# A graph message kernel: the scatter of messages runs over four-block segments instead of all 25 blocks

## The diff under test

The blocks are put into seven segments of four (192 columns each; the last has three unused blocks). During set-up the kernel finds, for each pass, the highest and the lowest source in the lists, and from these the first segment and the number of segments that the pass touches, packed into one word of `pass_row`. In a pass, VectorE and TensorE load that word into registers and loop over the touched segments alone. A segment has a half PSUM bank. VectorE's wait for the buffer `spread[r]` is now against a register, as a pass adds as many counts as it has segments; the mask `hot_m` is made after the spread product instead of ahead of the message.

```diff
     TB = 11
     ST = CW // U
     PT = (QC - 1) * ST
-    BACK = 2
     DUMMY = (0, 0, 1, 1)
     NTAB = EMB + H
     NCH = NB * H
-    SEG = [(5, 0, 9), (6, 9, 17), (7, 17, 25)]
+    SB, NSEG = 4, -(-NB // 4)
+    SW = SB * H
+    KB = -(-LISTC // P)
     COUNT_BANK = (0, 1)
 
     rec_dram = nc.dram_tensor("hidden_table", (P * ROWP, REC), F32).ap()
...
         adapt_junk = low_part(EMB)
         msg = low_part(H)
         hot_m = [low_part(P) for _ in range(2)]
-        spread = [low_part(NCH).rearrange("p (b h) -> p b h", b=NB) for _ in range(2)]
+        spread = [low_part(NSEG * SW).rearrange("p (b h) -> p b h", h=H) for _ in range(2)]
+        pass_row = low_part(KB * P + 2).bitcast(I32)[:1]
         assert used[0] <= ROOM
         used[0] = low_mark
 
...
 
         def bk(b, lo, hi, rows=P):
             return psum[:rows, b * 512 + lo:b * 512 + hi]
+
+        def seg_bank(g, n):
+
+            lo = 4 * 512 + g * 256
+            return psum[:, lo:lo + n] if isinstance(g, int) else psum[:, bass.ds(lo, n)]
 
         def two_banks(b):
             return psum[:, b * 512:(b + 2) * 512].rearrange("p (k c) -> p k c", k=2)[:, :, :TILES // 2]
...
 
         def first_of(t0, m):
             return nc.s_assert_within(t0 + m * VIS, 0, CODES - VIS, skip_runtime_bounds_check_because="a range ends at most VIS - 1 tiles past the last tile")
+
+        def pass_range(eng, t, u):
+
+            word = eng.value_load(pass_row[0:1, bass.ds(t * U + u, 1)], min_val=8, max_val=8 * NSEG + NSEG - 1)
+            return eng.snap(word % 8, min_val=0, max_val=NSEG - 1), eng.snap(word // 8, min_val=1, max_val=NSEG)
+
+        def seg_of(g0, q):
+            return nc.s_assert_within(g0 + q, 0, NSEG - 1, skip_runtime_bounds_check_because="a range of segments ends at the last one")
 
         def cols_of(a, w, n):
             return a[:, w * n:(w + 1) * n] if isinstance(w, int) else a[:, bass.ds(w * n, n)]
...
                 mm = pe.transpose(bk(1, h * P, (h + 1) * P, 1), packed[:, h:h + 1], ident[:, :])
             mm.then_inc(ranges_turned, 1)
             pe.wait_ge(tables_ready, 1)
+            for k in range(KB):
+                mm = pe.transpose(psum[:, 4 * 512 + k * P:4 * 512 + k * P + EP], keys[:EP, k * P:(k + 1) * P], ident[:EP, :EP])
+            mm.then_inc(keys_turned, 1)
+            pe.wait_ge(segs_ready, 1)
+            for k in range(KB):
+                mm = pe.transpose(psum[:1, 6 * 512 + k * P:6 * 512 + (k + 1) * P], segs[:, k:k + 1], ident[:, :])
+            mm.then_inc(segs_turned, 1)
             pe.wait_ge(slots_clear, 2)
             with pe.Fori(0, EARLY // U) as j:
                 for g in range(NG):
...
                     count(j * U + g, g)
 
             pe.wait_ge(small_loaded, SMALL * 16)
-            for bank, lo, hi in SEG:
-                pe.matmul(bk(bank, 0, (hi - lo) * H), zeros_h[:, :P], zeros_h[:, :(hi - lo) * H], start=True, stop=False, skip_group_check=True)
+            pe.wait_ge(passes_ready, 1)
+            for g in range(NSEG):
+                pe.matmul(seg_bank(g, SW), zeros_h[:, :P], zeros_h[:, :SW], start=True, stop=False, skip_group_check=True)
             pe.wait_ge(silu_done, TURNS * NG + 2)
             pe.matmul(bk(3, 0, H), zeros_h[:, :P], zeros_h[:, :H], start=True, stop=True).then_inc(gate_summed, 1)
             n_more = more_turns(pe)
...
             def add_messages(t, u):
 
                 r = u % 2
+                g0, n_segs = pass_range(pe, t, u)
                 pe.wait_ge(spread_made, t * U + u + 1 + MADE0)
                 pe.sem_inc(pe_tick, 1)
-                for bank, lo, hi in SEG:
-                    mm = pe.matmul(bk(bank, 0, (hi - lo) * H), hot_m[r], spread[r][:, lo:hi, :].rearrange("p b h -> p (b h)"), start=False, stop=False, skip_group_check=True)
-                mm.then_inc(spread_summed, 1)
+                with pe.Fori(0, n_segs) as q:
+                    g = seg_of(g0, q)
+                    pe.matmul(seg_bank(g, SW), hot_m[r], spread[r][:, bass.ds(g * SB, SB), :].rearrange("p b h -> p (b h)"),
+                              start=False, stop=False, skip_group_check=True).then_inc(spread_summed, 1)
 
             def turn(t, w):
                 for u in range(U):
...
             then_wait(v.tensor_copy(tile_row[:, :], row_f[:1, :GROUPS]))
             v.sem_inc(tables_ready, 1)
 
+            v.wait_ge(keys_turned, 1)
+            turned_k = psum[:, 4 * 512:4 * 512 + KB * P].rearrange("p (k e) -> p k e", e=P)[:, :, :EP]
+            v.tensor_reduce(ends_k[:, :KB], turned_k, AX.X, ALU.max)
+            then_wait(v.tensor_reduce(ends_k[:, KB:], turned_k, AX.X, ALU.min))
+            then_wait(v.tensor_copy(ends_ki, ends_k))
+            then_wait(v.tensor_scalar(segs_i, ends_ki, 10 + 7 + SB.bit_length() - 1, None, ALU.logical_shift_right))
+            then_wait(v.tensor_scalar(segs_n, segs_i[:, :KB], 8.0, 8.0, ALU.mult, ALU.add))
+            then_wait(v.scalar_tensor_tensor(out=segs, in0=segs_i[:, KB:], scalar=-7.0, in1=segs_n, op0=ALU.mult, op1=ALU.add))
+            v.sem_inc(segs_ready, 1)
+
             then_wait(v.tensor_copy(lists_i, lists))
             entry_i = entry.bitcast(I32)
             v.tensor_scalar(lists_t, lists_i, 1023, None, ALU.bitwise_and)
...
             v.tensor_copy(embs, type_rows[:, :, EMB:])
             then_wait(v.tensor_tensor(nodes[:, :, EMB:], xs_in, mult.unsqueeze(2).to_broadcast([P, NB, H]), ALU.mult))
             v.sem_inc(nodes_ready, 1)
+            v.wait_ge(segs_turned, 1)
+            v.memset(pass_row[:, 0:2], 8)
+            then_wait(v.tensor_copy(pass_row[:, 2:], psum[:1, 6 * 512:6 * 512 + KB * P]))
+            v.sem_inc(passes_ready, 1)
 
             v.wait_ge(slots_clear, 2)
             v.wait_ge(codes_copied, 2)
...
                 v.wait_ge(tot_made, made + TOTS)
                 v.tensor_copy(cell_of(tot_parts, c, j, (TOTS - 1) * TB + 1)[:, ::TB], tot_now[:, :]).then_inc(tot_made, 1)
 
+            sum_need, sum_all = v.alloc_register("sum_need"), v.alloc_register("sum_all")
+            v.reg_mov(sum_need, 1)
+            v.reg_mov(sum_all, 1)
+
             def messages(t, u):
 
                 s, at = (u - 2) % U, (t if u > 1 else t - 1)
                 r = u % 2
+                g0, n_segs = pass_range(v, t, u)
                 v.wait_ge(ends_in[s], pass_in(at, s) * 32)
                 v.tensor_tensor_reduce(adapt_junk, drow[s][:, :EMB], erow[s], 1.0, 0.0, ALU.mult, ALU.add, adapt[s]).then_inc(v_chain, 1)
                 v.sem_inc(v_tick, 1)
-                v.wait_ge(spread_summed, t * U + u - BACK + 1 + SUM0)
-                v.tensor_scalar(hot_m[r], iota_w[:, :P], item[s][:, 2:3], rec[s][:, CWC:CWC + 1], ALU.is_equal, ALU.mult)
                 v.wait_ge(v_chain, (t * U + u) * 2 + 1)
                 v.sem_inc(v_tick, 1)
                 v.wait_ge(gate_copied, t * U + u + 1)
                 v.scalar_tensor_tensor(out=msg, in0=gate[s], scalar=adapt[s], in1=drow[s][:, EMB:], op0=ALU.add, op1=ALU.mult).then_inc(v_chain, 1)
                 v.wait_ge(v_chain, (t * U + u) * 2 + 2)
-                v.scalar_tensor_tensor(out=spread[r], in0=iota_w[:, :NB].unsqueeze(2).to_broadcast([P, NB, H]), scalar=item[s][:, 3:4],
-                                       in1=msg.unsqueeze(1).to_broadcast([P, NB, H]), op0=ALU.is_equal, op1=ALU.mult).then_inc(spread_made, 1)
+                v.sem_inc(v_tick, 1)
+                v.wait_ge(spread_summed, sum_need)
+                v.reg_mov(sum_need, sum_all)
+                v.reg_add(sum_all, sum_all, n_segs)
+                with v.Fori(0, n_segs) as q:
+                    g = seg_of(g0, q)
+                    v.scalar_tensor_tensor(out=spread[r][:, bass.ds(g * SB, SB), :], in0=iota_w[:, bass.ds(g * SB, SB)].unsqueeze(2).to_broadcast([P, SB, H]), scalar=item[s][:, 3:4],
+                                           in1=msg.unsqueeze(1).to_broadcast([P, SB, H]), op0=ALU.is_equal, op1=ALU.mult)
+                v.tensor_scalar(hot_m[r], iota_w[:, :P], item[s][:, 2:3], rec[s][:, CWC:CWC + 1], ALU.is_equal, ALU.mult).then_inc(spread_made, 1)
 
             with v.Fori(0, EARLY // U) as i:
                 for u in range(U):
...
             then_wait(v.tensor_reduce(stat_b[:, :], tot_parts[:, :, :].rearrange("p c b -> p b c"), AX.X, ALU.add))
             then_wait(v.tensor_scalar(stat_b[:, :], stat_b[:, :], 1e-8, None, ALU.max))
             then_wait(v.reciprocal(stat_b[:, :], stat_b[:, :]))
-            for bank, lo, hi in SEG:
-                last = v.tensor_tensor(work[:, lo:hi, :], bk(bank, 0, (hi - lo) * H).rearrange("p (b h) -> p b h", h=H),
+            for g in range(NSEG):
+                lo, hi = SB * g, min(SB * g + SB, NB)
+                last = v.tensor_tensor(work[:, lo:hi, :], seg_bank(g, (hi - lo) * H).rearrange("p (b h) -> p b h", h=H),
                                        stat_b[:, lo:hi].unsqueeze(2).to_broadcast([P, hi - lo, H]), ALU.mult)
             then_wait(last)
             v.wait_ge(x_loaded, 32)
```

(22 more changed lines are left out.)

## The computation

```
gate = silu(edge_attr @ W1.T + b1) @ W2.T + b2
gate = gate + sum(emb[z[src]] * (emb[z[dst]] @ adaptW.T), -1, keepdims=True)
cw   = where(d < 6.0, 0.5 * (cos(pi * d / 6.0) + 1.0), 0.0)
mj   = node_mult[dst]
msg  = gate * h[dst] * (cw * mj)[:, None]
agg  = segment_sum(msg, src, N) / clip(segment_sum(mj, src, N), 1e-8, None)[:, None]
x    = layernorm(x + layernorm(h + agg) * gamma + beta)
```

## Where the time went without the edit

| what | before |
|---|---|
| time, median of 3 | 1351.18 us (1347.97 to 1358.21) |
| the profiled execution | 1342.01 us, span 1340.2 us |
| PE busy | 1028.9 us (77%) |
| DVE (VectorE) busy | 1058.3 us (79%) |
| ACT (ScalarE) busy | 735.0 us (55%) |
| POOL (GpSimd) busy | 656.0 us (49%) |
| granted TensorE clock, mean | 0.934 |
| 400 to 800 us, busy | PE 333.44, DVE 357.67, ACT 298.20, POOL 305.76 us |

### Its profile

The page is one execution under the profiler, slowest core; times in us unless marked ns, Lnnn a source line. Parts: engine busy times, 40 slices in busy tenths (PEclk is TensorE's granted clock), DMA queues, the critical chain, the costliest instruction groups (busy, mean ns, idle before and its releaser), DMA issues.

```text
span 1340.2 us, 33079 instructions
## 1 busy us (share of the span) xinstructions
PE 1028.9 (77%) x5842; PEld 686.8 (51%) x5843; DVE 1058.3 (79%) x2681; ACT 735.0 (55%) x2149; POOL 656.0 (49%) x598
## 2 busy tenths in 40 slices
PE   1899588878888878888888887888888815098895
PEld 1788465654444444444444444444444412098894
DVE  5675788887989988988899888998889986954523
ACT  1444234446787777777777877778677780000002
POOL 6600200007777787767777777777777732000000
PEclk9999989898999999999999999999999968598998
DMA  4455644441111111111111111111111211000000
GB/s 108 121 189 185 209 132 155 135 136 24 18 19 20 17 18 19 20 28 18 19 19 20 19 18 31 17 18 20 17 18 20 19 20 24 0 2 0 0 1 19
DMA packets 78530, 63.46 MB, mean 47 GB/s; under 512 B 47460, under 2 KB 67908, under 8 KB 78378
## 3 DMA queue, kind: packets, MB, share of 16 engines
q1 hardware_dynamic: 56158, 42.62, 11.2%
q0 software_dynamic: 17968, 18.58, 7.7%
q10 hardware_dynamic: 4380, 1.99, 0.6%
HBM read 37.75 MB, written 25.39 MB: 47 GB/s over the span
## 4 chain that ended last, share of the span: by engine, by line
PE 22%; issue 22%; DVE 18%; POOL 12%; DMA 10%; DVEq 7%; ACT 5%; ACTq 3%; SPq 1%; POOLq 0%
PE psum L908 9%; PE psum L820 6%; DMA low<-hidden_table,low 5%; POOL low L573 5%; POOL low L570 4%; PE psum L882 4%; DVE low L1067 3%; DVE low L1109 3%; POOL low L569 3%; ACT low L710 3%; DVEq L391 2%; DVEq L1067 2%; DVE low L1137 2%; DMA low<-node_table,low 2%; DVE low L1088 2%
## 5 line engine op out<-in xcount | busy, mean ns | idle before, releaser
L882 PE MATMUL psum<-low 128*128 128x384 f32 (+1 forms) x1044 | 416.0, 536 | 105.8 <-DVE low L1109 100.8
L1067 DVE TENSOR_SCALAR low<-iota_w,low,win_off 128x350 f16<-128x350 f16 x1120 | 341.1, 372 | 29.3 <-issue 24.6
L569 POOL DMA_INDIRECT low<-hidden_table,low x172 | 220.3, 1281 | 251.0 <-DVE low L1109 163.0
L710 ACT ACTIVATE low<-iota_w,low 128x128 f16<-128x128 f16 x840 | 263.9, 390 | 94.6 <-issue 94.1
L882 PEld LDWEIGHTS psum<-low 128*128 128x128 f32 x1044 | 191.3, 196 | 235.1 <-issue 189.6
L1109 DVE SCALAR_TENSOR_TENSOR low<-iota_w,low 128x1200 f32<-128x1200 f16 x174 | 255.8, 1470 | 6.1
L836 PE MATMUL psum<-low 128*128 128x350 f16 x1120 | 217.0, 326 | 39.2 <-DVE low L1070 33.3
L573 POOL DMA_INDIRECT low<-node_table,low x174 | 201.2, 1156 | 54.9 <-issue 41.5
L570 POOL DMA_INDIRECT low<-emb_table,low x174 | 186.4, 1072 | 53.0 <-issue 52.4
L836 PEld LDWEIGHTS psum<-low 128*128 128x128 f16 x1120 | 107.0, 102 | 113.1 <-DVE low L1070 45.3
L908 PE MATMUL psum<-low,big 128*128 128x144 bf16 x1875 | 123.4, 231 | 53.5 <-DVEq L1216 45.4
(11 more groups left out here) (205 smaller groups left out, 940.4 us busy)
## 6 DMA issues: line engine op xcount, KB each, us to landing
hidden_table<-big SPq DMA_DIRECT2D x75, 255.0 KB, 2.5
big<-in_edge_attr_dram SPq DMA_DIRECT2D x75, 195.3 KB, 2.6
low<-emb_table,low POOLq DMA_INDIRECT x174
low<-node_table,low POOLq DMA_INDIRECT x174
low<-near_lists SPq DMA_DIRECT2D x172, 2.0 KB
low<-hidden_table,low POOLq DMA_INDIRECT x172, 3.0
big<-in_edge_attr_dram SPq DMA_DIRECT2D x25, 78.1 KB
hidden_table<-big SPq DMA_DIRECT2D x25, 76.5 KB
```

The lines of the kernel that those rows point to most:

```text
L569: gp.indirect_dma_start(rec[u], None, table, bass.IndirectOffsetOnAxis(ap=item[u][:, 0:1].bitcast(I32), axis=0)).then_inc(rec_in[u], 16)
L710: off = act.activation(off_l[:, e, :], iota_w[:, :P], ACT.Abs, bias=lo_sb[:, bass.ds(t + e, 1)], scale=-1.0)
L882: mm = pe.matmul(bk(bank, 0, (hi - lo) * H), hot_m[r], spread[r][:, lo:hi, :].rearrange("p b h -> p (b h)"), start=False, stop=False, skip ...
L1067: hot = v.tensor_scalar(hot_w[u % 2][e], iota_w[:, :WC], code[:, bass.ds(t + e, 1)], cols_of(win_off, w, 1), ALU.subtract, ALU.is_equal)
```

## Timing with the edit

Run time went up by 25.1%.

The changed kernel takes 1696.28 us (median of 4, 1684.72 to 1696.52) beside 1354.05 us for the kernel before: 1.251 times as long, 95% interval 1.244 to 1.259. The forecast was 1362 us.

A forecast was written before the change was run, and what follows sets the result against it. The prediction took GpSimd's gathers to fill the 4.61 us pass. It summed 1351 us, 6 us for passes 0 to 0.1 us longer and 6 us of set-up to 1363, and predicted 1362 us, range 1328 to 1402.

The forecast's parts named there:

- the product's work lay mostly beside the path: Sorted-list stage: GpSimd's gathers fill 4.5 of a pass's 4.61 us, so the spread product and its matmuls are mostly off the path.
- the sizes of the work: VectorE's 192-wide segment product takes 420 ns, a pass touches 2.6 segments (1.1 us instead of 1.47), set-up adds about 6 us.
- Half of it, exposed behind the message's wait, eats the 0.37 us: VectorE's pass: half of 0.8 us sequencer work per window, priced from the early windows, cancels the 0.37 us saved on the product.
- that GpSimd would go on setting the pass, with VectorE beside it: Sorted-list stage: GpSimd's three gathers and issue, together 4.5 us, fill the pass; the change leaves them alone.
- PE should fall from 2.4 us of work to about 1.2: TensorE's work in a pass of the sorted-list stage falls from 2.4 to about 1.2 us, which frees little.
- the sum for the other side: Shorter PE and VectorE turns halve their 10% of the chain, loops hide: 0.15 us a pass, 1330 us; faster by over 1%: 0.24.

## Review

### Why the prediction was wrong

The main cause of the slowdown from 1354 to 1696 us is VectorE's loop over the segments: undoing it alone brought back 214 of the 342 us. VectorE's sequencer has to work through branches and computed addresses around products that take 0.42 us each, and then reaches the next window late. With that loop replaced by the one long product, and the rest of the change kept, the kernel took 1482.1 us. With VectorE's part of the change alone and TensorE's instructions as before it took 1708.8 us in its one run. Three short products took 1340.3 us in fixed places and, in one run, 1601.5 us as a loop, with the mask and the wait for the buffer moved as in the change.

- **Right: the product's work lay mostly beside the path.** The prediction said that GpSimd filled the pass of 4.6 us and that shorter spread work would free little. With the product cut from 1470 to 420 ns in a fixed place, and no loop, the kernel took 1319.6 us, 2.3% less than before.
- **Right: the sizes of the work.** It put a segment's product at 420 ns (measured 421), a pass at 2.6 segments (417 products in 174 passes are 2.40) and the set-up at 6 us (7.2, by the start of the early windows).
- **Wrong, the step that failed: "Half of it, exposed behind the message's wait, eats the 0.37 us".** The new sequencer work was put at 0.4 us a pass, so that it would cancel the shorter product. The pass was to become 0 to 0.1 us longer and became 2.06 us longer: the trace shows VectorE's idle time in a pass going from 0.51 to 2.88 us. On the pass that was read closely, 0.81 us passed ahead of the first product, two gaps of 0.25 us between products, and 0.92 us between the mask and the next window; 0.26 us stood before the message, where the mask had been. The prediction counted the new instructions alone, at a price taken from the early windows. It missed that the old 1.47 us product had been the time in which the sequencer prepared the next window at no cost: idle time before that window went from nothing to 0.88 us a pass, and was back at nothing with the loop undone. The same shows with short products in fixed places: three that take 1.08 us together left 0.31 us of idle time there, one of 0.42 us left 0.97 us, half of it without a wait for another engine.
- **Wrong: that GpSimd would go on setting the pass, with VectorE beside it.** VectorE had only 0.51 us of idle time a pass. With 3.78 us of work and 2.88 us of idle time, most of it with no wait for another engine, its pass took 6.65 us, well over the 4.5 us that the forecast gave GpSimd, and so VectorE became the engine that sets the pass. GpSimd then waited 446 us for list entries between 350 and 1400 us, and those wait for VectorE.
- **Wrong: "PE should fall from 2.4 us of work to about 1.2".** In 400 to 1000 us the sums were busy 202.2 us in 87 passes, 2.3 us each. A matmul record of 192 columns took 550 ns, one of 384 had taken 535. The granted clock in the passes fell from 0.96 to 0.59, a mean between its levels of 1.2 and 2.4 GHz. With TensorE's loop, the set-up and the late mask, but one long product on VectorE, the kernel took 1445.3 us, 96 more than the kernel before, and there a segment took 0.83 us. The two losses don't add up: VectorE's part alone took 1708.8 us, no less than both together.
- **What the register load and the wait on a register cost** is small beside that: 37 us, between 1482.1 us with them and 1445.3 us without, both with one long product on VectorE, where TensorE set the pass. With the loop in place, load, first-segment arithmetic and set-up together come to 107 us (1708.8 us less the 1601.5 us of the loop over three fixed segments, one run each). How these 107 us divide was not tried, nor was the mask behind the products run alone.
- **A slip in the sum for the other side.** The prediction took half of 10% of the chain for 0.15 us a pass and 1330 us. Half of 10% of 770 us is 38 us, or 0.23 us a pass, which gives about 1319 us, below its range. It bears nothing on the outcome, which lies on the other side.

The Trainium skill, in its page "Perfetto Trace Analysis", section Sequencer Loop, says that a sequencer pushes engine instructions into a queue but carries out control instructions itself. The traces agree: three products without control instructions between them ran in 1.08 us with no gap, while the loop showed 0.10 us between two, 0.25 us where the first segment is added.

The Trainium skill, in the same page "Perfetto Trace Analysis", section Matmul Optimizations, says that the matmul engine scales its power with utilization, so that matmuls should run back to back in batches. The granted clock agrees only in part. It was 0.96 in the kernel before, 0.82 with VectorE's loop alone, where TensorE was busy 270.07 of 400 us, and 0.67 with TensorE's loop alone, where it was busy 338.75 of 400 us, more than the 333.44 us of the kernel before. Part of that busy time is the lower clock itself, as each record is longer.

### What to carry to other kernels

A product cut to the part that matters pays only if the instruction stream stays ahead of the engine. Before making a long instruction into a loop of short ones, look at what the sequencer does under the long one, and add that to the price of each trip. Where the pieces can stand in fixed places, unroll them: the kernel with the same three products took 1340 us unrolled and 1601 us as a loop (with the mask and a wait moved as well). And a cut on an engine that has half a microsecond of room in a pass can lose more than it could ever have gained, here 342 us against the 27 us that a short product in a fixed place gained.

### What was not expected of the hardware

- TensorE's granted clock was lower in the passes of every kernel with matmuls in a loop with computed addresses: 0.59 in the changed kernel, 0.69 with VectorE's loop undone and 0.67 with TensorE's loop alone, although PE was not less busy in the last than in the kernel before at 0.96. In the kernel before, the sums ran as six records to a pass without a break; with TensorE's loop some passes show them as pairs with 0.21 to 0.26 us between them. The other matmuls of the pass became slower with it, the counting ones from 323 to 449 ns.
- The clock was also lower where only VectorE was late and TensorE's instructions were untouched: 0.82 and 0.84 in the two kernels with a loop on VectorE alone. In the first of them the same six records took 2.26 us at a granted clock of 1.00 where TensorE had been idle 0.57 us before, and 3.80 us at 0.58 where it had been idle 4.76 us:

```profile
705.06 2.26 PE L919 MATMUL psum<-low 128*128 128x432 f32 x6 [0.57 <-DVE low L1166]
...
713.61 3.80 PE L919 MATMUL psum<-low 128*128 128x432 f32 x6 [4.76 <-DVE low L1166]
```

- On VectorE's sequencer a loop trip with computed addresses held back the next 0.42 us product by 0.10 us where the address is the trip count times four, and by 0.25 us (0.31 us in VectorE's part alone) where a register is added first.
